# Adjacency strips loaded in pairs and block-diagonal weights loaded packed, in a graph layer followed by a mixture-of-heads layer on eight cores

**Profile.** How to read it: one execution, slowest core, us unless ns; L and a number is a source line. 1 busy time by engine, 2 the same in 40 slices (tenths; PEclk the granted TensorE clock), 3 DMA queues, 4 the chain that set the end, 5 groups by cost and what they waited for, 6 DMA issues and landing times.

```text
span 216.0 us, 4045 instructions; the slowest of 8 cores (212.4 to 216.0 us)
## 1 busy us (share of the span) xinstructions
PE 202.2 (94%) x1355; PEld 118.8 (55%) x1355; DVE 154.5 (72%) x441; ACT 111.8 (52%) x235; POOL 41.6 (19%) x41
## 2 busy tenths in 40 slices
PE   5899899989999999999999999999999999999970
PEld 2344344544436545576554686757577776676440
DVE  2369974465767883579877888798768786996734
ACT  8931121251791437943159846699474779442111
POOL 3005330010000000200000306651497830000000
PEclk9999999999999999999999999999699999999996
DMA  5999999999999926994000000000000000000000
GB/s 112 275 311 313 321 344 321 289 310 327 325 333 326 324 92 155 299 306 160 3 0 2 0 6 15 5 0 0 3 0 3 2 3 0 3 3 15 0 0 12
DMA packets 10564, 28.72 MB, mean 133 GB/s; under 512 B 1200, under 2 KB 2096, under 8 KB 10544
## 3 DMA queue, kind: packets, MB, share of 16 engines
q1 hardware_dynamic: 10544, 28.46, 42.0%
HBM read 28.19 MB, written 0.26 MB: 132 GB/s over the span
## 4 chain that ended last, share of the span: by engine, by line
PE 67%; SPq 12%; DMA 9%; DVE 6%; ACT 3%; issue 2%; DVEq 0%; ACTq 0%
PE bank_A L1342 18%; DMA blocks<-adj_turned 9%; SPq L836 6%; PE bank_O L1455 5%; PE bank_S L1421 4%; SPq L826 4%; PE bank_A L1442 3%; PE bank_E L1442 3%; PE bank_O L1471 3%; PE bank_E L1356 2%; PE bank_S L1442 2%; PE bank_A L1421 2%; PE bank_M L1421 2%; DVE probs L803 2%; PE bank_M L1455 1%
## 5 line engine op out<-in xcount | busy, mean ns | idle before, releaser
L1342 PE MATMUL bank_A<-blocks,xn 128*128 128x512 f32 x128 | 61.5, 602 | 2.4 <-DMA blocks<-adj_turned 1.7
L1342 PEld LDWEIGHTS bank_A<-blocks,xn 128*128 128x128 f32 x128 | 22.6, 189 | 24.8 <-issue 20.2
L803 POOL TENSOR_TENSOR probs<-probs 128x768 f32<-128x768 f32 (+3 forms) x12 | 18.5, 1549 | 86.4 <-PE bank_O L1455 85.9
L994 DVE TENSOR_REDUCE chunk_max<-bank_S 128x1 f32<-128x512 f32 (+1 forms) x39 | 24.4, 625 | 9.6 <-PE bank_S L1421 9.3
L1421 PE MATMUL bank_S<-keys,queries 96*128 96x512 f32 (+1 forms) x39 | 19.0, 486 | 0.0
L945 DVE CUSTOM_DVE_ANT_0 strips<-strips,blocks 128x512 f32<-128x512 f32 (+3 forms) x24 | 14.3, 605 | 3.8 <-DMA strips<-adj_rows 3.1
L803 POOL TENSOR_TENSOR blocks<-blocks 128x1024 f32<-128x1024 f32 x6 | 14.2, 2379 | 9.4 <-PE bank_O L1455 8.8
L1310 PE MATMUL bank_S<-ident_bf 128*128 128x512 bf16 x48 | 13.5, 426 | 2.2 <-POOL ident_bf L865 2.2
L1225 ACT ACTIVATE keys<-bank_S 32x512 fp32r<-32x512 f32 x24 | 14.1, 589 | 1.5 <-PE bank_S L1393 1.1
L945 DVE CUSTOM_DVE_ANT_0 probs<-probs,blocks 128x512 f32<-128x512 f32 (+3 forms) x16 | 11.1, 708 | 5.2 <-DMA probs<-adj_rows 5.1
L994 DVE TENSOR_REDUCE chunk_max<-bank_A 128x1 f32<-128x512 f32 (+1 forms) x20 | 12.4, 631 | 2.5 <-PE bank_A L1421 2.4
(11 more groups left out here) (291 smaller groups left out, 416.8 us busy)
## 6 DMA issues: line engine op xcount, KB each, us to landing
blocks<-adj_turned SPq DMA_DIRECT2D x32, 512.0 KB, 14.2
strips<-adj_rows SPq DMA_DIRECT2D x12, 256.0 KB, 14.2
probs<-adj_rows SPq DMA_DIRECT2D x12, 256.0 KB, 14.8
strips<-adj_diagonal SPq DMA_DIRECT2D x3, 640.0 KB, 9.9
x<-x_tokens SPq DMA_DIRECT2D x4, 256.0 KB, 10.5
pack<-weights SPq DMA_DIRECT2D x1, 837.5 KB, 18.8
probs<-adj_diagonal SPq DMA_DIRECT2D x1, 640.0 KB, 16.1
pack<-weights SPq DMA_DIRECT2D x1, 320.0 KB, 11.9
```

What stands on the lines that cost most here:

```text
L803: last = engine.tensor_tensor(total, total, prob_view(other, strip, many), ALU.add)
L994: dve.reduce_max(chunk_max[:, g, 2 * h + half, c:c + 1], bank_of("chunk", i)[:, 0:cols], AX).then_inc(s["cmax"], 1)
L1342: last = pe.matmul(bank[:], xn[:, first + j, :], blocks[:, n % BLOCK_RING, j, :], start=i == 0 and j == 0, stop=i == BLOCKS - 1 and j == B ...
```

**Starting point.**

| what | value |
|---|---|
| median of 3 runs | 217.23 us (216.92 to 217.39) |
| profiled execution, its own time | 217.76 us |
| its span on the slowest core | 216.0 us (cores 212.4 to 216.0) |
| mean granted TensorE clock, by core | 0.984 to 0.997 |
| busy: TensorE / VectorE / ScalarE / GpSimd | 202.2 / 154.5 / 111.8 / 41.6 us |
| moved by DMA | 28.72 MB in 10564 packets |
| filler matmuls (L1310) between 11 and 92 us | 6.60 us, all before 44 us |
| chain that ended last | TensorE 67%, SyncE's queue 12%, DMA 9%, VectorE 6%, ScalarE 3% |

**Reference program.**

```python
def reference(x, adj, ...):                       # x 2048x128, adj 2048x2048, all float32
    # graph layer
    h = layernorm(x)
    nbr = adj @ h
    edge = einsum('ij,ji->i', adj, adj)[:, None]   # adjacency against its own transpose
    x = x + concatenate((h, nbr, edge), axis=1) @ gnn_weight + gnn_bias
    # attention layer, one sequence of 2048: NH = 4 heads of D = 32, NE = 4 query sets for each head
    sx = einsum('bsh,ndh->bnsd', layernorm(x), hl_w) + hl_b
    q, k, v = per-head 32x32 products of sx with wq (4 of them), wk, wv
    att = softmax(q k^T * sqrt(32) + causal)       # 2048 keys, 4x4 query sets
    out = att @ v
    mixed = out weighted by softmax(gate(out))
    hn = layernorm(mixed + sx)
    hx = layernorm(fc2(relu(fc1(hn))) + hn)        # 32x32 weights, the same for every head
    return x + hx * softmax(hx @ fgate_w.T)
```

**Change tried.** Outside the diagonal, `adj_rows` is laid out on the host so that two row tiles are adjacent in each partition, and one 512 KB transfer brings both (`strip_pair`). The nine block-diagonal squares (k, v, four q, fc1, fc2, centre) leave the packed weights. They come as nine compact 32-column pieces for each head (144 KB) into a buffer that is free then; GpSimd sets a tile `whole` to zero at the start, and ScalarE copies the four diagonal bands into it (`expand`), for which the products with these weights wait. The planner's assumed load time for a MiB goes from 3.5 to 3.25 us, and all ranks and bumps are new, so that every engine's order is planned again.

```diff
 def strip_load(u):
     g, j = EDGES[u]
-    return u - j % GT if j // GT == g else u
+    return u - j % GT if j // GT == g else u - j % BLOCK_TILES
...
-MB = 3.5
+MB = 3.25
...
-    add(("rest_w",), "SP", 0.75 * MB, [("acc", 0, 2)], rank=0.6)
+    add(("rest_w",), "SP", 0.52 * MB, [("acc", 0, 2)], rank=0.6)
...
-        add(("strip", u), "SP", 0.25 * MB * (DIAG / GW if diagonal else 1.0), after, rank=0.5 + n * 0.01 + 0.005)
+        add(("strip", u), "SP", 0.25 * MB * (DIAG / GW if diagonal else BLOCK_TILES), after, rank=0.5 + n * 0.01 + 0.005)
...
+    add(("expand",), "ACT", 1.9, [("rest_w",)])
...
+        whole = sb("whole", [P, N_BY_HEAD, P])
+        for name, at in BY_HEAD_AT.items():
+            w[name] = whole[:, at:at + (NE if name == "q" else 1), :].rearrange("p x c -> p (x c)")
...
+        def compact():
+            return heads_out[:, 0].rearrange("p e q -> p (e q)")[:, 0:N_BY_HEAD * D].rearrange("p (x d) -> p x d", d=D)
...
+        def strip_pair(u):
+            slot = strip_slot(u)
+            if slot < STRIP_RING:
+                return strips[:, slot:slot + BLOCK_TILES, :].rearrange("p j c -> p (j c)")
+            return probs[:, (slot - STRIP_RING) // 2, :, :].rearrange("p h q -> p (h q)")
...
                     sp.dma_start(pack[:, PACK_FIRST:PACK_W], a["weights"][:, PACK_FIRST:PACK_W]).then_inc(rest_w_in, 16)
+                    sp.dma_start(compact(), a["weights_by_head"]).then_inc(by_head_in, 16)
                     sp.dma_start(masks[:], a["token_masks"]).then_inc(masks_in, 16)
...
-                    to, rows = (diagonal_strips(u), a["adj_diagonal"][g]) if diagonal else (strip_of(u, slice(0, GW)), a["adj_rows"][g, j])
+                    to, rows = (diagonal_strips(u), a["adj_diagonal"][g]) if diagonal else (strip_pair(u), a["adj_rows"][g, j // BLOCK_TILES])
                     sp.dma_start(to, rows).then_inc(strip_in[strip_slot(u)], 16)
...
+            pool.memset(whole[:], 0.0).then_inc(consts, 1)
...
                 if kind == "centre_g":
                     pool.wait_ge(rest_w_in, 16)
+                    pool.wait_ge(s["expand"], 1)
...
+                elif kind == "expand":
+                    act.wait_ge(consts, 4)
+                    act.wait_ge(by_head_in, 16)
+                    for h in range(NH):
+                        rows = slice(D * h, D * h + D)
+                        last = act.activation(whole[rows, :, rows], compact()[rows], ACT.Copy)
+                    last.then_inc(s["expand"], 1)
...
                     pe.wait_ge(s["sxT"], nth("sxT", g))
+                    pe.wait_ge(s["expand"], 1)
                     pe.matmul(bank[:], w["k"], sxT[:], start=True, stop=True).then_inc(s["keys"], 1)
...
+        rows = rows.reshape(NG, BLOCKS, BLOCK_TILES, P, GW).transpose(0, 1, 3, 2, 4).reshape(NG, BLOCKS, P, BLOCK_TILES * GW)
```

More of the change, by code:

```diff
@@ L48 @@
 for _name, _n in (("gnn_w", 2 * H), ("gnn_w3", H), ("gnn_w3_rows", H), ("gnn_bias", H),
-                  ("hl", P), ("k", P), ("v", P), ("q", NE * P), ("gate", NE * NH * NE), ("gate_0", NE * NH * NE), ("gate_1", NE * NH * NE), ("fc1", P), ("fc2", P),
-                  ("centre", P), ("centre_g", P), ("gate_cg", NH * NH), ("fgate", NH), ("gate_b", NH * NE), ("fnorm_b", D), ("hl_b", 1), ("ln_g_col", 1),
+                  ("hl", P), ("gate", NE * NH * NE), ("gate_0", NE * NH * NE), ("gate_1", NE * NH * NE),
+                  ("centre_g", P), ("gate_cg", NH * NH), ("fgate", NH), ("gate_b", NH * NE), ("fnorm_b", D), ("hl_b", 1), ("ln_g_col", 1),
                   ("ln_b_col", 1), ("fnorm_g_col", 1), ("fnorm_b_col", 1), ("fc1_b", 1), ("fc2_b", 1)):
@@ L54 @@
 PACK_FIRST = PACK["hl"][0]
+BY_HEAD = ("k", "v", "q", "fc1", "fc2", "centre")
+BY_HEAD_AT = dict(zip(BY_HEAD, (0, 1, 2, NE + 2, NE + 3, NE + 4)))
+N_BY_HEAD = NE + 5
 BACK = H + NH * NH
@@ L186 @@
 RANKS = {
[L187 to L192, removed]
@@ L193 @@
-    "edge_sum": (-140.75, -239.03, 211.62, 162.03), "nbr": (64.93, -34.13, -72.31, -309.77),
-    "base": (-124.32, -113.42, -747.44, 366.19), "edge_w": (-218.96, 52.06, -224.75, -82.29),
[4 rows of a table removed]
[L199 to L214, removed]
@@ L215 @@
-    "mix_turn": (116.16, 130.13, 230.98, 93.91), "gate_shift": (-212.37, 86.19, -216.52, 45.15),
-    "gate_exp": (-26.91, -26.57, -288.56, -88.44), "shared": (-125.98, 402.98, -39.84, -130.94),
[3 rows of a table removed]
-    "fxT": (139.98, 16.14, 6.59, 18.73), "nonzero": (169.28, -198.45, -284.99, -404.77),
[4 rows of a table removed]
-    "out_exp": (-167.35, -236.52, -71.46, -258.18), "result": (153.21, -404.06, -39.92, -262.16),
-    "store": (-625.76, 113.2, 40.56, -132.27), "turn_over": (4130.35, 224.34, -54.33, 231.85),
-    "resid": (-90.59, -149.07, -40.01, 881.29), "fc_m": (-82.19, -145.25, -144.36, -177.97),
@@ L228 @@
[L228 to L233, removed]
+    "expand": (39.07, 1, 1, 1), "warm": (34.19, -26.36, 221.49, 126.03),
@@ new lines @@
+    "key_ones": (183.93, 49.13, -136.82, -123.88), "masks": (74.03, 1, 1, 1),
+    "stats1": (59.05, -153.44, -163.01, 223.05), "rstd": (32.57, -48.85, 171.45, -78.52),
+    "refine": (-402.32, 36.03, -335.36, -318.89), "xn": (-46.63, 0.43, 172.24, 501.12),
+    "xn_b": (441.62, -927.48, 144.43, -105.27), "bias": (236.71, 245.88, 610.14, -324.67),
+    "turn": (168.02, 13.35, -3.5, 879.75), "xnT": (314.34, 138.11, -33.09, -152.66),
+    "zero": (111.83, 17.81, 297.34, 288.84), "cols": (-3.58, -160.28, 509.7, 368.22),
@@ new lines @@
+    "edge_sum": (85.16, 38.98, -54.17, -179.72), "nbr": (129.48, -73.78, -49.03, -68.86),
+    "base": (36.32, 235.61, 140.07, 139.39), "edge_w": (-1.07, 57.41, 585.26, -876.69),
[4 rows of a table added]
+    "features": (4489.77, -328.23, 525.18, 40.94), "sxT": (38.96, -523.76, -302.44, 160.01),
+    "keys": (-189.33, -116.06, 148, 91.15), "queries": (-304.67, 23.51, -237.91, 128.18),
+    "hi_k": (-272.46, -73, 95.46, 336.35), "lo_k": (184.1, 108.6, -256.87, 469.26),
+    "hi_q": (-286.88, 103.63, 333.57, 444.92), "lo_q": (171.96, 295.68, 62.9, 245.14),
@@ new lines @@
+    "values": (385.08, 282.57, 50.33, 5419.74), "v": (466.35, -68.73, -59.4, -150.15),
+    "own": (-429.28, -199.06, -269, 104.9), "own_back": (-84.69, 504.74, 128.55, 148.5),
+    "acc": (430.85, -175.79, 544.01, 728.02), "edge": (224.67, -190.96, 318.75, -624.68),
+    "col_sum": (-213.22, 92.37, -298.58, -103.59), "chunk": (7.71, -28.38, -622.66, 91.67),
+    "cmax": (-360.98, 459.66, 858.53, 189.43), "row_max": (117.77, 399.55, -253.22, 27.37),
+    "turn_max": (140.79, 703.69, -247.56, -7.46), "max_rows": (40.21, -143.09, -313.75, -139.44),
@@ new lines @@
+    "scores": (-610.39, 248.64, -47.26, -245.08), "exp": (48.31, 88.79, 135.4, 73.05),
+    "pv": (146.22, -366.2, -295.8, 153.69), "add_pair": (-172.59, 718.43, 166.71, -29.39),
+    "add_quad": (-12.09, -0.62, -149.68, 32.56), "pair_v": (-494.18, -52.25, -241.1, 346.8),
+    "quad_v": (286.45, 322.72, -9.28, -69.47), "sums": (-259.5, -188.72, 223.82, 1044.98),
+    "row_sums": (-60.97, 44.51, -211.53, 136.67), "early": (44.42, 147.28, 151.58, 160.46),
+    "sum_turn": (-37.39, 592.47, -12.53, 189.78), "logits": (-9.34, -157.88, 35.02, -89.47),
@@ new lines @@
+    "mix_turn": (116.16, 215.7, 230.98, 602.44), "gate_shift": (-212.37, 550.61, -216.52, 100.17),
+    "gate_exp": (-26.91, 328.33, -288.56, 225.86), "shared": (-125.98, -140.84, -39.84, -96.45),
[3 rows of a table added]
+    "fxT": (139.98, -38.75, 6.59, -582.53), "nonzero": (169.28, -392.06, -284.99, 185.23),
[4 rows of a table added]
+    "out_exp": (-167.35, 36.56, -71.46, 28.24), "result": (153.21, -309.77, -39.92, 395.11),
+    "store": (-625.76, 143.74, 40.56, -209.24), "turn_over": (4540.12, 224.34, -54.33, 231.85),
+    "resid": (-90.59, -70.99, -40.01, 451.76), "fc_m": (-82.19, -168.45, -144.36, -24.88),
@@ new lines @@
+    "back_x": (159.45, 160.63, -97.04, -43.94), "back_y": (285.99, -155.18, -19.36, 357.53),
+    "back_g": (-136.49, 39.95, 162.24, 65.83), "sum2": (544.01, -29.25, 141.9, 186.3),
+    "refine2": (-247.98, -54.48, 394.05, -38.77), "out_max": (-4.35, 321.36, -75.37, -154.17),
+    "kept": (-285.26, 4300.47, 219.31, 113.81), "weigh": (-419.84, -40.7, 555.05, -103.53),
+    "centre_g": (320.18, 109.98, -165.03, 163.44), "gate_g": (172.79, -43.57, 147.68, -97.91),
+    "gate_c": (729.86, 218.53, -87.2, 223.08), "gate_cg": (-352.01, -202.64, 393.28, -60.62),
@@ L236 @@
 BUMPS = {
[L237 to L244, removed]
+    ("warm", 2): -57.4, ("warm", 6): -117.2, ("warm", 7): -20.5, ("hi_k", 1, 0): 0.9, ("bias", 2): 64.3,
+    ("keys", 2): -132.0, ("hi_k", 2, 0): 6.3, ("features", 3): -159.0, ("hi_q", 3, 2): 278.1, ("acc", 0, 5): -100.3,
+    ("acc", 3, 5): -179.5, ("edge", 0, 4): 203.6, ("edge", 0, 15): 93.7, ("edge", 1, 14): 215.6,
+    ("edge", 3, 12): 64.4, ("chunk", 3): 49.7, ("cmax", 5): -29.8, ("cmax", 26): -3.3, ("chunk", 34): -108.5,
+    ("chunk", 40): 1259.6, ("chunk", 49): -231.6, ("cmax", 56): 104.8, ("chunk", 63): -51.1, ("cmax", 66): -61.2,
```

(35 more changed lines are left out.)

**Predicted.** Memory was taken to bound the kernel up to about 48 us, TensorE after. From 217.2 us, minus 1.4 (fewer weight bytes), minus 0.3 (paired strips), plus 0.2 (unpacking), gave 215.7 us, range 214.0 to 217.3.

**Effect.** New time over old: 1.0112, so slower.

The changed kernel took 218.92 us, the one before 216.72 us (medians of 11 runs each): ratio 1.0112, 95% interval 1.0074 to 1.0150. It is slower, and outside the forecast range. The profiled execution took 218.92 us; its slowest core spans 217.1 us.

The account below looks back on a forecast made before the run.

Parts of the forecast that it names:

- Up to about 48 us the loads set the pace, then TensorE.: Core waits for memory to about 48 us, DMA 99% busy at 321 GB/s; then TensorE carries the chain without a gap.
- the 37.00 of 37 us given for it: Between 103 and 140 us, TensorE's busy time, given as evidence that it carries the chain without a gap.
- The 432 KB less: Weight transfer issued at 26.4 us, 837.5 KB before, shrinks by 432 KB; at 321 GB/s this saves 1.4 us.
- the longer rows: Paired strips move the same bytes in 12 transfers of 512 KB for 24 of 256 KB: 0 to 0.8 us, likely 0.3.
- can take it up: Between 11 and 48 us TensorE can use the time saved, since its fillers alone were 6.6 us.
- the 1.7 us forecast: Gain before 48 us from the transfers: 1.4 us for fewer weight bytes and 0.3 us for paired strips.
- The unpacking: Four ScalarE copies of 32x288, 1.6 to 2.2 us together; only their place before the first keys costs, perhaps 0.2 us.
- The new orders: Replanned engine orders move everything, worth half a microsecond either way, most of it in the end from 178 us on.
- The strongest case against: Orders planned for too early loads: TensorE waits 2 us before blocks or pairs, 48 to 76 us; 218.0 us, slower 0.15.

**Why the prediction was wrong.**

The forecast was 215.7 us and faster; the changed kernel took 218.92 us where the one before took 216.72, a ratio of 1.0112. The main cause is the replanned orders, and of them the place of two sets of narrow products near 148 us, around which TensorE's clock then falls to half on more cores. With the old transfers and the new orders the kernel took 1.36% longer than the kernel before (0.90 to 1.81), with the new transfers and the old orders 0.28% (-0.04 to 0.59). With only those two sets and the two steps that use them moved 3 to 4 us on, the changed kernel came down from 1.0112 to 1.0033 times the kernel before, about 1.7 us (0.0079 x 216).

- **"Up to about 48 us the loads set the pace, then TensorE."** This held in part. In the trace from which it was read the loads run at 321 GB/s, and TensorE waits for blocks between 24 and 60 us, 1.2 us on the slowest core and about 0.65 us on the mean one. On the chip of the later comparisons, where they run a little faster, the same orders have no such wait on any core. Behind 48 us TensorE is busy without a gap, 52 of 52 us up to 100 us on the slowest core; the 37.00 of 37 us given for it lie where the loads have ended (DMA share 0.02). The step also led to the omission of the clock below, since being busy was taken for running at full speed.
- **The 432 KB less are worth 1.4 us and the longer rows 0.3 us, and TensorE "can take it up", as its fillers were 6.6 us.** This step failed. With the new transfers and the old orders the loads ran faster, 329 against 320 GB/s from 11 to 48 us on the same chip, but the time didn't fall (216.32 against 215.56 us; mean span of the cores 212.8 against 212.7). The fillers (matmuls that only fill foreseen idle time) stand in TensorE's fixed order and run whether a load is early or not: 6.60 us of them between 11 and 48 us with the old transfers, 6.99 us with the new ones. With the new orders, which have 4.45 us of fillers there, the same transfers did help: TensorE waited for blocks for 1.5 us on the mean core with the old transfers and for 0.3 us with the new ones, and was 1.1 us less behind at 72 us. So of the 1.7 us forecast about 1.1 came, by one trace of each kernel, and only together with orders that cost more.
- **The unpacking costs 0.2 us.** Its length was right: four copies of 0.44 us, 1.8 us for a forecast of 1.6 to 2.2. They end at 44.6 us, ahead of the first product with them, at 50.4 us. Its cost in time wasn't measured by itself; transfers and unpacking together gave 1.0028 (0.9996 to 1.0059).
- **The new orders are worth half a microsecond either way, most of it behind 178 us.** This term decided the outcome and was mis-sized: with the old transfers they cost 2.9 us (0.0136 x 215.56). Nor was its place right. The backlog of TensorE (time passed less its own work at full clock) grew in the changed kernel by 0.5 us more than before between 48 and 72 us, by 0.6 us more from there to 108 us, by 1.4 us more between 144 and 156 us, and by nothing more from there to 192 us.
- **The granted clock wasn't in the forecast at all.** The page of before showed a 6 among the nines at 150 us, and 0.83 for 150 to 160 us on the slowest core, which said that this kernel can fall to half clock there. In the profiled runs 2 of 8 cores lost 1.7 us each between 140 and 160 us before the change; after it four cores lost 1.7 us and two 3.4 us (clock 0.91 and 0.83 of 20 us), a mean of 1.7 against 0.4 us. As the slowest of eight cores is the metric, this counts more than its mean.
- **The strongest case against: TensorE stands 2 us before blocks or pairs between 48 and 76 us.** Slower was named, but with the wrong mechanism. The changed kernel's slowest core was idle for 0.65 us between 40 and 75 us, and that behind a copy of ScalarE, not a load; the waits for blocks from 48 to 76 us are 0.4 and 0.2 us on two cores and none on the others.

What TensorE did before the clock fell is shown by its rows. On the changed kernel's slowest core it was busy 9.72 of the 10 us from 140 to 150, but with narrow products close together: from 143.3 us eight records of 128 columns, a turn of maxima, sums, a short wait for VectorE, eight records of 16 columns, and from 149.2 us, where the clock then fell, eight of 4 columns. In the kernel before, the first two stood 5.3 and 1.9 us further ahead of the set of 16 columns, and there was no wait. Moving the two narrow sets took the fall away on most cores; which property of this stretch brings it on, their few columns, what stands ahead of them or the short wait, was not separated. The Trainium skill, in TensorE: Matmul & The Clock Gate, section What's actually happening, says that a clock gate is opened by recent activity, that it has two states, 1.2 and 2.4 GHz, and that its observation runs free of the kernel's start. That fits these rows: in every profiled execution the clock is at 1.00 or at 0.50 and at nothing between, and the same program has the fall on six cores and not on two. The section HAM oscillation of that page of the Trainium skill lays the falls of its example to long idle gaps; here TensorE was idle for only 0.28 of the 10 us from 140 to 150 on the slowest core, where the clock fell at 149.6 us, and the measurement decides.

**What to carry to other kernels.**

A TensorE that is busy all the time can still lose time. Read the granted clock by stage and on every core, and treat a stretch where one or two cores dip as one that a reordering can push over on most of them. In such a stretch, try moving sets of narrow products away; here that gave back 1.7 us. Fillers in a fixed order hide what faster loads could give: bytes saved before a stretch of fillers are worth something only if fillers go too. When a change comes with a new plan, price the plan by itself: run the data change with the old orders and the new orders with the old data. And when moving one step in an engine's fixed order, move its consumers far enough as well, or the wait moves to them.

**What the runs showed that I had not expected.**

- The clock fell to half on a TensorE that was busy for 19.7 of 20 us, on 6 of 8 cores that run the same program; spans without the fall were 212.9 and 213.4 us, with it 215.0 to 217.1.
- A kernel that left TensorE idle for 0.65 us more between 140 and 160 us (busy 19.07 instead of 19.72 of 20 us) was faster by about 0.8%, as its clock held.
- Half clock between 8 and 18 us, on all eight cores, cost hardly anything where TensorE also waits and runs fillers: with it gone on six of eight cores, the ratio moved from 1.0033 to 1.0014, inside the intervals.
- The same transfers were worth 0.1 us to the orders with 26 or 27 fillers between 11 and 48 us, and 1.1 us to those with 16.
- The time of the slowest core grew by 2.7 us with the new orders alone (216.6 against 213.9) and that of the mean core by 1.9 (214.6 against 212.7): a fall that comes by chance costs more where the slowest of eight is the metric.
